# Experts as 64-row matmuls between the attention slots, with six of 16 passes behind them

## The diff under test

- In the slots experts run in pairs of groups, one pair for every two slots. Each 128-row matmul becomes two of 64 rows; the first half of a pair of groups takes rows 0 to 63 of one group beside rows 64 to 127 of the other, the second half the reverse, each group in its own bank. Both groups end together, and the next two wait for both evictions.
- The order of a pair of slots is now: values of the two slots before, scores of the second key chunk, half of the pair of groups, both scores of the second slot, the other half, the first scores of the next slot.
- 10 passes run in the slots, six in the tail as 128-row matmuls.
- In the second batch's layer norm, x tiles 9 to 15 come into `vh` once the last values are done, moments of tiles 0 to 7 are taken in slots and those of 8 to 15 in a pass of the tail, and one square root and one shift serve all 16 tiles.
- At the start the value weights are loaded without a wait, x loads from the fourth on wait for the second tile, and V follows the transposes by 2 tiles instead of 5.

```diff
 NQ = 4
 NSLOT = 160
-FILL = (10, 14)
-LAG_V = 5
+NBETWEEN = 10
+LAG_V = 2
 LAG_T = 2
 LAG_W = 9
 WIN0 = (0, 2, 6, 12)
@@ -31,7 +31,7 @@
 
 def moment_slot(m):
 
-    return {150: 0, 152: 1, 154: 2}.get(m)
+    return m // 20 if m % 20 == 16 else None
 
 
...
 def tail_steps(s):
 
 
-    out = []
+    out = [("moe", p // 8, p % 8, tt) for p in range(NBETWEEN, 15) for tt in range(NT)]
...
@@ -186,14 +185,14 @@
         if s == 0:
             src = kTf if tt < 8 else qof
             return src[:, (tt % 8) * 1024:(tt % 8 + 1) * 1024]
-        if tt in (0, 9):
+        if tt == 0:
             return XS[:, 0:1024]
-        return kTf[:, ((tt - 1) % 9) * 1024:((tt - 1) % 9 + 1) * 1024]
+        src = kTf if tt <= NP else vhf
+        return src[:, (tt - 1) % NP * 1024:((tt - 1) % NP + 1) * 1024]
 
     def done_in(m):
 
-        first = sum(FILL) * (m // 2) + (FILL[0] if m % 2 else 0)
-        return range(first // 8, (first + FILL[m % 2]) // 8)
+        return range(m - 1, m + 1) if m % 2 else range(0)
 
     s_id = sem("id")
...
-        def experts(s):
-            for icol in range(2):
-                for e in range(8):
-                    if (icol, e) != (1, 7):
-                        for tt in range(NT):
-                            yield from group(s, icol, e, tt)
-
-        def scores(s, m):
+        def two_groups(s, j):
+
+
+            p, ta = 2 * j // NT, 2 * j % NT
+            icol, e = p // 8, p % 8
+            ld = load_no(s, "ex", icol, e)
+            g = GN[(s, icol, e, ta)]
+            if ta == 0:
+                wait_weights(ld)
+            if g >= 2:
+                t.wait_ge(s_ac, g)
+
+            def part(tt, fc, lo, start):
+                return t.matmul(P[tt % 2][:, 0:512],
+                                xnT[lo:lo + 64, fc * L + tt * 128: fc * L + (tt + 1) * 128],
+                                W[ld % 2][lo:lo + 64, fc * 512:(fc + 1) * 512],
+                                start=start and fc == 0, stop=not start and fc == NFC - 1)
+
+            for fc in range(NFC):
+                part(ta, fc, 0, True)
+                mb = part(ta + 1, fc, 64, True)
+                if fc == NFC - 1:
+                    mb.then_inc(s_hf, 1)
+                yield
+
+            t.wait_ge(s_hf, s * NSLOT // 2 + j + 1)
+            for fc in range(NFC):
+                ma = part(ta, fc, 64, False)
+                mb = part(ta + 1, fc, 0, False)
+                if fc == NFC - 1:
+                    ma.then_inc(s_mo, 1)
+                    mb.then_inc(s_mo, 1)
+                yield
+
...
             t.wait_ge(s_ve, 32 * (s + 1))
             t.wait_ge(s_t4, 32 * (s + 1))
             t.wait_ge(s_wa, 2 * (s + 1))
-            fill = experts(s)
-            for m in range(NSLOT):
-                scores(s, m)
-                if m % 2 == 0 and m > 0:
+            scores(s, 0, 0)
+            for j in range(NSLOT // 2):
+                m = 2 * j
+                fill = two_groups(s, j)
+                if m > 0:
                     values(s, m - 2)
                     values(s, m - 1)
-                for _ in range(FILL[m % 2]):
+                scores(s, m, 1)
+                for _ in range(8):
                     next(fill)
+                scores(s, m + 1, 0)
+                scores(s, m + 1, 1)
+                for _ in range(8):
+                    next(fill)
+                if m + 2 < NSLOT:
+                    scores(s, m + 2, 0)
             values(s, NSLOT - 2)
             values(s, NSLOT - 1)
...
             order = [(icol, e, tt) for icol in range(2) for e in range(8) for tt in range(NT)]
             for m in range(NSLOT):
                 dc, win, ds = SLOTS[m]
+                if m > 0:
+                    for g in done_in(m - 1):
+                        evict(s, *order[g])
                 if ds == 0 and m > 0:
                     pd, pw, _ = SLOTS[m - 1]
                     sums(s, pd, pw)
                 mask(s, m, 0)
-                ready = [order[g] for g in done_in(m)]
-                evict(s, *ready[0])
                 mask(s, m, 1)
-                for g in ready[1:]:
-                    evict(s, *g)
                 if dc > 0:
                     if WIN0[win] + ds == 6:
                         recip(s, dc - 1)
-                    if WIN0[win] + ds == 12:
+                    if WIN0[win] + ds == 18:
                         scale_out(s, dc - 1)
                 if s == 0 and moment_slot(m) is not None:
                     moments(1, moment_slot(m))
+            for g in done_in(NSLOT - 1):
+                evict(s, *order[g])
             sums(s, NP - 1, NWIN - 1)
             for kind, icol, e, tt in tail_steps(s):
                 if kind == "moe":
                     evict(s, icol, e, tt)
-                    if tt == (2 if s == 0 else 5):
+                    if (icol, e, tt) == (NBETWEEN // 8, NBETWEEN % 8, 5):
                         recip(s, NP - 1)
-                    if tt == (7 if s == 0 else 11):
+                    if (icol, e, tt) == (NBETWEEN // 8, NBETWEEN % 8, 11):
                         scale_out(s, NP - 1)
-                    if s == 0:
-                        shift(1, tt)
-                        if tt + 3 < NT:
-                            moments(1, tt + 3)
+                    if s == 0 and (icol, e) == (1, 4) and tt % 2 == 1:
+                        moments(1, NP + tt // 2)
+                    if s == 0 and (icol, e, tt) == (1, 5, 5):
+                        v.wait_ge(s_rs, 2 * NT)
+                        v.scalar_tensor_tensor(nmr[:, :], mvar[:, 0:2 * NT:2], -1.0, rstd[:, :],
+                                               op0=ALU.mult, op1=ALU.mult).then_inc(s_nm, NT)
                 elif kind == "wo":
                     evict(s, icol, e, tt)
                 elif kind == "bv":
...
             out_rows(s, NP - 1, NWIN - 1)
             if s == 0:
-                root(1, 0)
+                sc.wait_ge(s_va, 2 * NT)
+                sc.activation(rstd[:, :], lr2[:, :], AF.Sqrt).then_inc(s_rs, NT)
                 for k in range(NT + 1):
-                    if k + 1 < NT:
-                        root(1, k + 1)
                     if k < NT:
                         normalise(1, k)
...
             g.dma_start(out=Z[:, half * 4096:(half + 1) * 4096], in_=wv_d[half]).then_inc(s_wv[half], 16)
 
         g.dma_start(out=idb[:, :], in_=idn_d).then_inc(s_id, 16)
-        g.wait_ge(s_x[2], 16)
         load_v(0)
         g.dma_start(out=gws[:, :], in_=gw_d).then_inc(s_gw, 16)
...
-                        if p + 2 < 16:
-                            load_expert(s, (p + 2) // 8, (p + 2) % 8)
-                        else:
-                            load_expert(s, 1, 8)
-            if s == 0:
-                g.wait_ge(s_rb, 32 * NP)
-                load_v(0)
-                g.wait_ge(s_on, NP)
-                load_v(1)
-            g.wait_ge(s_mo, GN[(s, 1, 7, NT - 1)] + 1)
-            load_expert(s, 0, 8)
+                        load_expert(s, (p + 2) // 8, (p + 2) % 8)
+            for p in range(NBETWEEN, 16):
+                if p == 13 and s == 0:
+                    g.wait_ge(s_av, win_no(s, NP - 1, NWIN - 1) + 1)
+                    load_v(0)
+                    g.wait_ge(s_on, NP)
+                    load_v(1)
+                g.wait_ge(s_mo, GN[(s, p // 8, p % 8, NT - 1)] + 1)
+                if p + 2 < 16:
+                    load_expert(s, (p + 2) // 8, (p + 2) % 8)
+                else:
+                    load_expert(s, 15 - p, 8)
             if s == 0:
...
         for tt in range(NT):
             x_load(0, tt)
+            if tt == 2:
+
+                y.wait_ge(s_x[1], 16)
         for dst, src in ((bqk, bqk_d), (gbt, gb_d), (eye, eye_d), (scl, scl_d)):
...
 
             if s == 0:
+
+                y.wait_ge(s_av, win_no(s, NP - 1, NWIN - 1) + 1)
                 for tt in range(9, NT):
-                    y.wait_ge(s_xn, NT + 1 if tt == 9 else NT + tt - 8)
                     x_load(1, tt)
-                y.wait_ge(s_xn, 2 * NT)
+                y.wait_ge(s_xn, NT + NP + 1)
             for tt in range(NT):
```

More of the change, by code:

```diff
@@ L67, in group_numbers @@
     for s in range(BC):
-        for icol in range(2):
-            for e in range(8):
-                if (icol, e) != (1, 7):
-                    for tt in range(NT):
-                        num[(s, icol, e, tt)] = len(num)
+        for p in range(NBETWEEN):
+            for tt in range(NT):
+                num[(s, p // 8, p % 8, tt)] = len(num)
         for kind, icol, e, tt in tail_steps(s):
@@ L120, in build_program @@
     vh = sb("vh", (128, NT * DM), BF16)
+    vhf = vh[:, :].bitcast(F32)
     R1 = sb("R1", (128, 8192), F32)
@@ L257, in build_program @@
     s_mo = sem("mo")
+    s_hf = sem("hf")
     s_ac = sem("ac")
@@ L376, in scores @@
+        def scores(s, m, kp):
             dc, win, ds = SLOTS[m]
             mg = s * NSLOT + m
[L378 to L388, removed]
+            kc = ds * 2 + kp
```

(9 more changed lines are left out.)

## What the kernel has to compute

```python
# per batch: x is 2048 x 1024, 16 heads of 64, 8 experts
xn = layernorm(x)
q, k, v = xn @ Wq.T + bq, xn @ Wk.T + bk, xn @ Wv.T + bv   # q, k get rope, q is scaled
dots = where(i < j, -1e5, q @ k.T)                         # causal
o = softmax(dots) @ v
attn = o @ Wo.T + bo
w = softmax(xn @ gate_w + gate_b); w = w * (w >= 0.1); w = w / sum(w)
ffn = sum over e of w[:, e] * (xn @ expert_w[e] + expert_b[e])
out = x + attn + ffn
```

## Baseline

| | |
|---|---|
| Median of 3 runs | 1835.96 us |
| Profiled execution, its own time | 1839.92 us |
| Its span on the slowest core (core 1) | 1838.4 us |
| TensorE matmul busy | 1787.3 us, 97% |
| ScalarE / VectorE / GpSimd busy | 903.2 / 835.3 / 189.8 us |
| TensorE share of the chain that ended last | 93% |
| Slots of the first batch, 230 to 800 us: TensorE busy | 565.6 of 570 us |
| First tail, 800 to 880 us: TensorE busy | 66.3 of 80 us |

### Its profile

How to read it: one execution, slowest core, us unless ns; L and a number is a source line. 1 busy time by engine, 2 the same in 40 slices (tenths; PEclk the granted TensorE clock), 3 DMA queues, 4 the chain that set the end, 5 groups by cost and what they waited for, 6 DMA issues and landing times.

```text
span 1838.4 us, 34464 instructions; the slowest of 8 cores (1829.3 to 1838.4 us)
## 1 busy us (share of the span) xinstructions
PE 1787.3 (97%) x12018; PEld 738.0 (40%) x12018; DVE 835.3 (45%) x1490; ACT 903.2 (49%) x1568; POOL 189.8 (10%) x186
## 2 busy tenths in 40 slices
PE   4999999999999999997999999999999999999999
PEld 3444433333333333333444444333433333333344
DVE  6678334344443444447415883343443434334343
ACT  6232465556555555565221324555566555565500
POOL 0366100000000000000003670000000000000000
PEclk9999999999999999999999999999999999999999
DMA  9554511121264222226463544111112642121263
GB/s 266 89 111 97 149 25 36 36 48 36 45 181 88 36 47 36 36 36 147 129 201 112 115 95 132 24 25 36 36 27 48 158 93 36 24 36 25 46 186 136
DMA packets 104995, 150.11 MB, mean 82 GB/s; under 512 B 58880, under 2 KB 59136, under 8 KB 98176
## 3 DMA queue, kind: packets, MB, share of 16 engines
q1 hardware_dynamic: 97056, 97.18, 18.6%
q0 software_dynamic: 7776, 50.74, 16.8%
HBM read 156.07 MB, written 25.30 MB: 99 GB/s over the span
## 4 chain that ended last, share of the span: by engine, by line
PE 93%; DMA 5%; SPq 1%; DVE 1%; issue 0%; ACT 0%; DVEq 0%; ACTq 0%
PE P L361 53%; PE P L448 12%; PE P L384 8%; PE P L404 7%; PE P L313 6%; PE P L412 3%; DMA s_kT<-x 2%; PE P L336 1%; PE P L356 1%; DMA rec<-s_RR 1%; DMA s_XS<-rec 1%; DMA part<-s_R 1%; PE P L298 0%; DMA s_RS<-s_Z 0%; PE P L323 0%
## 5 line engine op out<-in xcount | busy, mean ns | idle before, releaser
L361 PE MATMUL P<-s_w,s_xnT 128*128 128x512 bf16 x4096 | 945.5, 381 | 12.3 <-DVE s_R L581 12.3
L862 ACT ACTIVATE s_Z<-P,s_negm 128x512 bf16<-128x512 f32 (+3 forms) x1280 | 692.4, 624 | 495.5 <-PE P L384 495.5
L581 DVE SCALAR_TENSOR_TENSOR s_R<-P,s_wcol,s_R 128x512 f32<-128x512 f32 x512 | 384.1, 751 | 601.3 <-PE P L361 601.2
L361 PEld LDWEIGHTS P<-s_w,s_xnT 128*128 128x128 bf16 x4096 | 374.5, 98 | 524.2 <-issue 120.4
L448 PE MATMUL P<-s_xnT,s_w 128*128 128x512 bf16 x1024 | 226.2, 379 | 0.9 <-DVE s_kT L584 0.9
L404 PE MATMUL P<-s_Z,s_vh 128*32 128x512 bf16 (+3 forms) x2560 | 179.0, 350 | 0.0
L384 PE MATMUL P<-s_qo,s_kT 64*128 64x512 bf16 (+3 forms) x1280 | 173.2, 349 | 2.0 <-DVE s_aug L735 2.0
L884 POOL DMA_DIRECT2D s_w<-wex x36 | 19.2, 533 | 1325.9 <-PE P L361 1325.9
L448 PEld LDWEIGHTS P<-s_xnT,s_w 128*128 128x128 bf16 x1024 | 97.7, 98 | 127.1 <-issue 13.5
L818 ACT ACTIVATE s_XS<-s_R 128x1024 bf16<-128x1024 bf16 x32 | 33.8, 1056 | 212.0 <-POOL s_R L918 212.0
L361 PE MATMUL P<-s_w,s_qo 128*128 128x512 bf16 x512 | 122.4, 382 | 0.0
(11 more groups left out here) (83 smaller groups left out, 758.1 us busy)
## 6 DMA issues: line engine op xcount, KB each, us to landing
s_w<-wex POOLq DMA_DIRECT2D x36, 1024.0 KB, 8.9
s_R<-x SPq DMA_DIRECT2D x64, 256.0 KB, 5.5
s_kT<-x SPq DMA_DIRECT2D x22, 512.0 KB, 7.8
s_w<-wqk POOLq DMA_DIRECT2D x8, 1024.0 KB, 9.7
s_kT<-s_R SPq DMA_DIRECT2D x128, 64.0 KB, 2.0
s_qo<-s_R SPq DMA_DIRECT2D x128, 64.0 KB, 2.0
s_XS<-rec SPq DMA_DIRECT2D x32, 256.0 KB, 4.7
part<-s_R SPq DMA_DIRECT2D x32, 256.0 KB, 5.1
```

Source lines behind the costliest of these rows:

```text
L361: mm = t.matmul(bank[:, 0:512], src[:, fc * L + tt * 128: fc * L + (tt + 1) * 128], wsl[:, fc * 512:(fc + 1) * 512], start=(fc == 0 and e ...
L581: v.scalar_tensor_tensor(a, bank[:, 0:512], wcol[:, tt * 8 + e: tt * 8 + e + 1], a, op0=ALU.mult, op1=ALU.add).then_inc(s_ac, 1)
L862: a = sc.activation(pt(m, kp, h)[:, off:512], P[2 + kp * 2 + h][:, off:512], AF.Exp, bias=negm[:, c:c + 1])
```

## Expected

TensorE was taken to bound the kernel in the attention stretch, losing time at changes of tile shape. From 1836 us, net 25 (53 saved, 28 given back) and 13 for the transposes' waits came off: 1798 us, range 1765 to 1848.

## Measured

Change in run time: -1.2%.

The changed kernel takes 1814.78 us against 1836.4 us: the ratio is 0.9878, with a 95% interval of 0.9855 to 0.9902, so 1.2% faster. Both times are medians of four runs, one of which ran at a lower clock each time (2109.77 and 2136.36 us); the ratio is that of the other three, whose medians are 1835.96 and 1813.89 us. The profiled execution took 1815.66 us, with spans of 1799.0 to 1814.1 us by core.

What follows compares the result with a forecast made beforehand.

Steps and rivals of the forecast that it cites:

- The size of a change of shape: TensorE in the slots: some 0.11 us per change of tile shape; three fewer in each of 160 slot pairs save 53 us.
- the term given back: Behind the 31 diagonal slot pairs of each batch: waiting for both evictions gives back 62 x 0.45, 28 us.
- The layer norm's term: Transposes: taking all moments ahead removes their waits for normalising apart from the first, 26.1 - 13.4 = 13 us.
- its margin: Early value weights and the longer last tail: worth a few us, left out of the sum.
- The way to the other side: 64-row score pairs themselves cost 0.055 us each, adding 141 us, about 1940 us; slower by over 2% had 0.12.

## Afterwards

### Why the prediction was right in direction and range, and too far

The prediction said 1798 us, within 1765 to 1848; measured were 1814.78 us, 21.6 us less than before where 38 were forecast. It gave 0.50 to a gain of more than 2% and 0.38 to one within 2%; it was 1.2%.

- **What the gain is.** The main cause is that experts of 64 rows have the shape of the scores, so that TensorE changes the shape of its tiles two times instead of five in a pair of slots. With whole-row matmuls in the same order, with the same passes behind and the same layer norm, the slots of both batches alone took 34.7 us more, and the kernel took 1850.27 us, 1.0029 of the kernel before (which took 1846.4 us on that occasion). That order has six changes in a pair of slots, though, one more than the kernel before. Against the kernel before, the changed kernel's slots gained 15.5 us in both batches, once the 138.0 us of moved passes per batch are taken out. The Trainium skill, "TensorEngine Tiling (Array Packing)", Key Properties, says that changing the tiling mode drains TensorE; it gives no price, and the traces here put it at about 0.11 us.
- **The size of a change of shape was right.** Forecast were three changes fewer, 3 x 0.11 us, in 160 slot pairs, 53 us. In the trace the losses between experts and scores were 17.3 + 8.7 = 26.0 us per batch, 52 us in both, and no change of shape is left there.
- **The first step that failed is the term given back.** Both expert banks now finish together, and the next two groups wait for both evictions, VectorE's additions of the results to the sum. Behind the diagonal slot pairs, where the causal mask shortens the work in between, the prediction put that at 62 x 0.45 = 28 us. Measured were 16.8 us per batch, 33.6 us: the evictions cost 0.32 us in each of 62 places, 20 us, and a second wait had been left out of the sum, that between the two halves of a pair of groups, 0.18 us in 64 diagonal pairs, 12 us. The second half waits until the first is through, and only four scores lie between them: full ones take 0.44 us and cover the wait, those of a diagonal pair are worth 0.16 us and don't. With evictions of 64 columns the first wait went (10.5 us of one batch's slots), and the second stayed; no run leaves out the second. That 28 lies as near to 33.6 as it does is in part luck, since one wait was put too long and the other left out.
- **The layer norm's term was read from waits that the change does not touch.** Forecast were 13 us: all waits of the transposes for normalising, 26.1 us, without the first, 13.4 us, were to go because moments are taken ahead. Moments are taken ahead for the second batch alone. On the core read, 10.3 us of those waits stand at the start, in the first batch's layer norm, and only 2.4 us in the tail with the second batch's. At the start the transposes' waits stayed (23.7 us before, 23.4 after on the slowest cores). The 3.3 us gained there go with the values' matmuls, which follow the transposes by 2 tiles instead of 5: the first began at 25.5 us instead of 29.6 in the median of the cores. The prediction had the start in its margin. The tail gained 7.1 us. Its matmuls waited 12.1 us in all before and 6.8 after, in the median; on the slowest core before, 5.6 + 4.7 = 10.3 of 15.5 us were waits for VectorE's additions. So the gains of the start and the tail, 10.4 us together, lie near 13 by luck. No run separates the parts of the new start and the new layer norm.
- **A new wait took part of the tails' gain.** VectorE came to the last scaling of the attention output before the reciprocals had landed, and stood 3.33 us on the slowest core with both expert banks full. With the scaling 21 groups later the first tail took 274.6 us, 10.8 us less than the 147.4 + 138.0 us before. The last tail, left as margin, gained 0.5 us; the same wait stood there, and 2.1 us would have come without it.
- **The slowest core lost more than the median.** The slots of the second batch took 607.8 to 608.0 us on all eight cores before. After, they take about 460.6 us on the best two and up to 467.9 on the slowest, where one gap of 4.92 us stands among the values. That had no term in the sum. On the best cores the slots of the second batch gained 607.8 - 138.0 - 460.6 = 9.2 us, which is what the losses give for one batch (26.0 - 16.8); in the median it is 6.4, and the gaps make up the rest.
- **The way to the other side did not occur.** It held that a pair of 64-row matmuls costs 0.055 us more of its own, 141 us in all. Sixteen of them take 1.72 us, 0.215 us per pair, the same as one whole-row matmul. The Trainium skill, "TensorEngine Tiling (Array Packing)", Key Properties, says that tiles work independently and can load and multiply in parallel; the trace agrees for two row halves that add into two banks.

In the median of the cores the stages sum to -3.3 + 0.4 - 9.1 - 7.1 + 0.8 - 6.4 - 0.5 = -25.2 us. Of that the slots' 15.5 us stand against 25 forecast and the first tail's 7.1 against 13.

### What to carry to other kernels

Where matmuls of different shapes alternate, count the changes and read their price from the distance between starts, not from busy shares: TensorE was at 97% before and after. A form of the filling work that has its neighbour's shape removes them, but look at once at what the lost time will no longer hide: here 33.6 us of waits for evictions and between halves, which were all but gone with the changes of shape put back. Before a wait is put into a sum, look at which stage it stands in: 10.3 of the 13 us forecast for the second batch's layer norm stood in the first batch's. And a vector operation that waits for a transfer belongs so late in its queue that the transfer has landed, since everything behind it waits too.

### What the runs showed that was not expected

Gaps in which TensorE waits for nothing that the profile shows, the longest on core 7. Timeline of the changed kernel:

```profile
1488.58 0.39 PE L430 MATMUL P<-s_Z,s_vh 128*32 128x512 bf16 x2
1493.50 0.93 PE L430 MATMUL P<-s_Z,s_vh 128*32 128x512 bf16 x6 [4.53 <-issue]
```

The windows of the same core (PE busy, PEld, DVE, ACT, POOL, granted clock, DMA share, GB/s) show the granted clock at 0.79 in the mean of that stretch, so a part of it at 1.2 GHz, and at 1.00 (2.4 GHz) ahead of it:

```profile
1484.00:1488.00 4.00, 4.00 (x44) 1.95 (x38) 1.20 (x4) 2.88 (x7) 0.00 (x0) 1.00 0.76 48
1488.00:1496.00 8.00, 3.47 (x36) 1.74 (x34) 2.31 (x4) 1.42 (x3) 0.00 (x0) 0.79 0.91 169
```

On the eight cores 13 gaps of 1.4 to 4.9 us stand in the slots of the changed kernel; in 12 of them a transfer of instructions (queue 8) begins within the gap or the microsecond ahead of it, though a core has only 124 of them in its whole span. In the thirteenth, one that had begun 2.2 us ahead and took 4.54 us was still under way. The kernel before has 104; its three gaps of 2.2 to 4.8 us in the slots name VectorE's evictions, and none of the 104 falls there. With the evictions cut to 64 columns, a transfer begins so in only 3 of 7 gaps of this size. That instructions came late is likely; why just there, and whether the load of the DMA engines (0.91 in that stretch) made them late, was not tried and stays open.
